# Two one-head attentions: sums of exponentials under each maximum, a logarithm in the shift row, and products by two groups of queries

## The chip, the cores and the metric

The kernel runs on one Trainium2 chip, on 8 cores. Each core computes one image of a batch of 8, with no exchange between cores. The metric is the device time in microseconds of the slowest core. PE is the matrix engine (TensorE), DVE VectorE, ACT ScalarE, POOL GpSimd, SP SyncE.

## The reference, cut to what matters

Four blocks follow one another on x of shape (8, 128, 24, 24); N = 576 pixels. The first is a small channel attention, the second a group norm with a four-head attention. The last two have what the change touches, an attention with one head of 16 channels:

```python
# block 3 (L2): weights Wq, Wk 16x128, Wv 128x128
q = einsum('mc,bcn->bmn', Wq, xf) + bq ; k = ... Wk, bk ; v = ... Wv, bv
wmat = softmax(einsum('bmi,bmj->bij', q, k), axis=-1)
x = alpha[0] * einsum('bcj,bij->bci', v, wmat) + x
# block 4 (L3): xs and xc, both bn_relu(3x3 conv of x); then
a = softmax of (q/2)·(k/2) over the second pixel, times v ; xs = gamma_sam * a + xs
xc = channel attention of xc (Gram matrix of 128x128, softmax) * gamma_cam + xc
out = 3x3 conv of concat(xs, xc), 256 -> 128 channels
```

## The kernel before, in words

One core holds its whole image in SBUF as [128 channels, 576 pixels]. PSUM is used as four pairs of banks, A to D; every use of a pair is a "use" with a count of fills (by PE) and drains (by ACT or DVE), and PE waits for a pair's drains before it fills it again. Every engine walks through the same hand-written list of steps in the same order and does its own part of each step, so an engine's queue is strictly in the order of the list: for the part that matters here the list is `_late_order()`, and `_plan()` gives each use its pair. `FILL` says how many idle matmuls of 512 columns (`warm`) PE issues ahead of a step, in a place where it would wait.

An attention n (n = 2 is block 3, n = 3 block 4) has 576 queries in five chunks: four of 128 and a tail of 64. q and k are stacked in `q_stack1` and `k_stack1` with high and low parts (64 rows) so that fp32r products keep their precision. For each chunk c:

- `max1` (top1, PE): two products of 96 rows by 288 keys give the scores of the chunk, queries on partitions. DVE (L933) takes the negated maximum of 576 numbers a partition, into `nrm1[:, c]`.
- `row1`: PE turns this column into a row (L1077, one column by 128); ACT (L701) copies it into row 96 of `q_stack1`, against a row of ones in `k_stack1`, so that the next product has the shift in it.
- `st1` (scores1, PE): five products, one per chunk of keys, each 97 rows by 128 queries, keys on partitions. ACT (L707, L710) takes the exponential into `probs1`.
- `pv1` (weighted1, PE, L1391): five fp32 products, `probs1` as weights, `vT1` with a 129th column of ones as the moving side; so the sum of the exponentials comes out as column 129. DVE takes its reciprocal (L939) and multiplies (L940).
- `yT` (transposed, PE, L1398): five fp32 transposes back to channels on partitions; DVE (`attended`, L956 and L959) adds the image. The residual is in two parts of rows, 0 to 15 after chunk 2 and 16 to 23 after chunk 4.

`vT1` (values1) is five fp32 products; ACT (L667, L670) scales them. In the attention n = 2 nothing else is there for PE to do: the direct 3x3 convolution `conv 0` (54 products, L1307) reads the attended image, in two parts of rows, `PARTS` 0 to 12 and 13 to 23. In the attention n = 3 the list puts pieces of `conv 1` between the steps: 36 products (L1330) of a Winograd convolution, the first 18 into one use of pair C, the last 18 into the next use of the same pair, which PE may take only when DVE has drained the first (`wino_sums`, L1007 and L1008, after ACT's copy, L726). After it come `ycT`, `gram`, the channel attention and `conv 2`.

Beside both attentions POOL prepares Winograd weights with two-input operations of 128x384 numbers (L554 to L567): 14 from 51.07 us on, and 13 from 79.29 us on. DVE's `batch_norms` (L900 to L902), three two-input operations on 128x2 numbers, each waiting for the one before, stand after the second `max1` of n = 2.

The list of n = 2 before, with what is inside it:

```python
order = [m[0], m[1], ("vT1", 2, 0), ("vT1", 2, 1), r[0], s[0], m[2], r[1], s[1], m[3], r[2], p[0], s[2], m[4], r[3],
         p[1], s[3], r[4], p[2], s[4], y[0], y[1], y[2], p[3], p[4], conv(0, 6), y[3], y[4], ...
```

Of the kernel before, what the change touches and what calls it, by code (L numbers as in the profile page):

```python
# [66 lines left out]
SH1, SZ1, SL1 = 4 * MID, 96, 97  # L67
# [16 lines left out]
FILL = {"load": 9, "max": 1, "stats": 6, "hn": 8, "row1": {(3, 0): 2},  # L84
        "st1": {(2, 0): 2, (2, 1): 2, (3, 0): 2}}
# [65 lines left out]

def _late_order():

    mx, row, st, pv, yT = ({n: [(kind, n, c) for c in range(NC)] for n in (2, 3)}
                           for kind in ("max1", "row1", "st1", "pv1", "yT"))
    conv = lambda which, n: ("conv", which, n)
    m, r, s, p, y = mx[2], row[2], st[2], pv[2], yT[2]
    order = [m[0], m[1], ("vT1", 2, 0), ("vT1", 2, 1), r[0], s[0], m[2], r[1], s[1], m[3], r[2], p[0], s[2], m[4], r[3],  # L160
             p[1], s[3], r[4], p[2], s[4], y[0], y[1], y[2], p[3], p[4], conv(0, 6), y[3], y[4],
             conv(0, PRODUCTS - 6 + 15), ("qk", 3, 0), conv(0, PRODUCTS - 15), conv(1, 8), ("qk", 3, 1), ("vT1", 3, 0),
             ("vT1", 3, 1), conv(1, 8)]
    m, r, s, p, y = mx[3], row[3], st[3], pv[3], yT[3]
    order += [m[0], conv(1, 2), m[1], r[0], s[0], m[2], conv(1, 4), r[1], conv(1, 4), s[1], m[3], p[0],
              r[2], conv(1, 4), s[2], m[4], p[1], r[3], conv(1, 6), s[3], p[2], r[4], y[0], y[1], s[4], p[3], ("ycT",),
              p[4], y[2], y[3], y[4], ("gram",),
              conv(2, 12), ("PcT",), conv(2, 6), ("cam_out",), conv(2, 2 * WINO_ALL - 18)]
    return order


def _plan():
# [16 lines left out]
    pairs = {("qk", 3, 0): "A", ("qk", 3, 1): "B", ("vT1", 2): "C", ("vT1", 3): "D", ("max1", 3, 1): "D", "max1": "A",
             "row1": "B", "pv1": "D", "yT": "A", "ycT": "B", "gram": "B", "PcT": "B", "cam_out": "B"}  # L190
    turns = iter("DABACABCAB")
    for s in _late_order():
        use = s if s[0] in ("qk", "max1", "row1") else s[:2]
        if use in begun or s[0] == "st1":
            continue
# [1285 lines left out]
```

## Time and profile before

| | us |
|---|---|
| median of 3 runs (111.87, 111.98, 113.1) | 111.98 |
| the profiled execution's own time | 113.15 |
| its span, core 6 (the slowest of 109.7 to 111.3) | 111.3 |
| PE busy, of the span | 103.7 (93%) |
| DVE busy | 70.7 (63%) |
| ACT busy | 55.7 (50%) |
| POOL busy | 57.3 (51%) |
| first attention: from the first `max1` to `conv 0` | 53.07 to 66.71 |
| second attention: from the first `max1` to `gram` | 79.61 to 95.66 |

The span runs from the first to the last instruction of the core; the execution's own time has some 1.85 us more around it. A row of the chain that ended last gives start and duration of a stretch of one line; "x10" counts instructions (an fp32 matmul shows as two).

### The profile page before, as it was taken

Reading aid. Unit: us, or ns where it says so; the run is one execution under the profiler, and the core shown is the slowest. Engines: PE = TensorE matmul, PEld = TensorE weight load, DVE = VectorE, ACT = ScalarE, POOL = GpSimd, SP = SyncE. Lnnn points to the kernel's source line nnn. Section 1 sums busy time; section 2 is a strip of 40 time slices with the busy share of each in tenths; the row PEclk is TensorE's granted clock in tenths of the full one; section 3 lists DMA queues with packets and bytes.
Section 4 is the critical chain, followed back from the end, with each engine's and each line's share of the span. In section 5 each row is a group of like instructions: output and inputs, shape, how many; then the busy total and the mean of one; then the engine's idle time right before and its main releaser. Section 6 shows DMA issues by size and latency. Waiting matters only on the chain.

```text
span 111.3 us, 2071 instructions; the slowest of 8 cores (109.7 to 111.3 us)
## 1 busy us (share of the span) xinstructions
PE 103.7 (93%) x735; PEld 79.5 (71%) x735; DVE 70.7 (63%) x167; ACT 55.7 (50%) x116; POOL 57.3 (51%) x61
## 2 busy tenths in 40 slices
PE   6995999799989999999999999999999999999990
PEld 2554654567766555557769889999779988689980
DVE  6572256699989753657856366916774531989951
ACT  4196531999898887005365460234543365050510
POOL 8980002099995066208999932400599991424200
PEclk9999589999999999999999999999999999999998
DMA  2789991035400000000000000000000000000002
GB/s 77 170 145 299 308 285 46 9 91 121 106 3 0 0 6 0 0 0 0 6 0 0 0 0 6 3 0 0 0 0 6 0 0 0 0 0 6 3 0 106
DMA packets 3226, 5.01 MB, mean 45 GB/s; under 512 B 1424, under 2 KB 2064, under 8 KB 3216
## 3 DMA queue, kind: packets, MB, share of 16 engines
q1 hardware_dynamic: 2928, 4.57, 15.1%
q10 hardware_dynamic: 288, 0.31, 1.4%
q8 instruction: 6, 0.10, 0.3%
q14 instruction: 4, 0.03, 0.1%
HBM read 3.70 MB, written 0.29 MB: 36 GB/s over the span
## 4 chain that ended last, share of the span: by engine, by line
PE 82%; ACT 6%; DMA 4%; DVE 2%; issue 2%; ACTq 0%; DVEq 0%
PE ps_D L1391 11%; PE ps_B L1077 10%; PE ps_C L1330 9%; PE ps_A L1077 8%; PE ps_C L1307 7%; PE ps_C L1077 7%; PE ps_D L1077 6%; PE ps_D L1330 4%; DMA wts<-weights 4%; PE ps_C L1233 3%; PE ps_B L1233 2%; PE ps_D L1136 2%; PE ps_C L1251 1%; PE ps_A L1398 1%; PE ps_B L1413 1%
## 5 line engine op out<-in xcount | busy, mean ns | idle before, releaser
L1391 PE MATMUL ps_D<-vT,probs 128*128 128x129 f32 (+1 forms) x100 | 13.2, 278 | 0.0
L1391 PEld LDWEIGHTS ps_D<-vT,probs 128*128 128x128 f32 (+1 forms) x100 | 11.8, 180 | 0.5 <-issue 0.2
L567 POOL TENSOR_TENSOR wino_l<-conv_f,wino_h 128x384 fp32r<-128x384 f32 x6 | 6.0, 1006 | 8.8 <-DVE k_stack L980 8.5
L738 ACT ACTIVATE q_stack<-probs 128x312 fp32r<-128x312 f32 x8 | 3.7, 461 | 12.4 <-DVE probs L433 12.3
L933 DVE TENSOR_REDUCE nrm<-ps_A 128x1 fp32r<-128x576 f32 (+1 forms) x7 | 5.3, 755 | 4.5 <-PE ps_A L1077 4.5
L529 POOL TENSOR_TENSOR q_stack<-pair_sums,qk_parts 32x576 fp32r<-32x576 f32 x4 | 5.6, 1404 | 4.9 <-ACT pair_sums L657 4.6
L1077 PE MATMUL ps_B<-q_stack,k_stack 97*128 97x128 f32 (+5 forms) x50 | 7.8, 277 | 0.0
L459 POOL TENSOR_TENSOR pair_sums<-probs 128x576 f32<-128x576 f32 x3 | 4.7, 1572 | 5.8 <-ACT probs L684 5.7
L1077 PEld LDWEIGHTS ps_B<-q_stack,k_stack 97*128 97x128 f32 (+3 forms) x50 | 6.0, 177 | 1.4 <-ACT q_stack L701 1.0
L707 ACT ACTIVATE probs<-ps_B 128x512 f32<-128x512 f32 (+1 forms) x8 | 4.3, 539 | 5.3 <-PE ps_B L1077 5.3
L939 DVE RECIPROCAL rec<-ps_D 128x1 f32<-128x1 f32 (+1 forms) x10 | 1.7, 166 | 7.8 <-PE ps_D L1391 7.8
L1077 PE MATMUL ps_A<-ones 128*128 128x512 bf16 x15 | 5.5, 536 | 1.1 <-DVE minus_half L812 1.1
L557 POOL TENSOR_TENSOR wino_h<-pair_sums,conv_f 128x384 fp32r<-128x384 f32 x6 | 6.1, 1011 | 0.2
L459 DVE TENSOR_TENSOR pair_sums<-probs 128x576 f32<-128x576 f32 x5 | 3.7, 771 | 3.7 <-ACT probs L684 3.7
L558 POOL TENSOR_TENSOR pair_sums<-pair_sums,conv_f 128x384 f32<-128x384 f32 x6 | 6.0, 1002 | 0.0
L567 POOL TENSOR_TENSOR wino_l<-pair_sums,wino_h 128x384 fp32r<-128x384 f32 x6 | 6.0, 1016 | 0.0
L980 DVE TENSOR_TENSOR k_stack<-probs,q_stack 128x312 fp32r<-128x312 f32 x10 | 5.1, 519 | 0.7 <-ACT q_stack L738 0.3
L513 POOL TENSOR_TENSOR rstd<-var_eps,minus_half 128x1 f32<-128x1 f32 x1 | 0.6, 568 | 8.7 <-DVE var_eps L859 8.7
L684 ACT ACTIVATE probs<-ps_D 128x576 f32<-128x576 f32 x7 | 4.6, 650 | 0.9 <-PE ps_D L1077 0.8
L1077 PEld LDWEIGHTS ps_A<-ones 128*128 128x128 bf16 x15 | 1.9, 133 | 4.1 <-issue 2.5
L1330 PE MATMUL ps_C<-q_stack,wino_l 128*128 128x288 f32 x24 | 4.7, 299 | 0.0
L1330 PE MATMUL ps_C<-q_stack,wino_h 128*128 128x288 f32 x24 | 4.7, 303 | 0.0
(296 smaller groups left out, 289.9 us busy)
## 6 DMA issues: line engine op xcount, KB each, us to landing
conv_f<-conv_w SPq DMA_DIRECT2D x4, 576.0 KB, 9.0
k_stack<-qk_parts SPq DMA_DIRECT2D x12, 72.0 KB, 2.1
wts<-weights SPq DMA_DIRECT2D x1, 461.0 KB, 5.2
probs<-x SPq DMA_DIRECT2D x1, 288.0 KB, 3.3
wts<-weights ACTq DMA_DIRECT2D x1, 208.5 KB, 4.5
out<-probs SPq DMA_DIRECT2D x1, 156.0 KB, 1.8
out<-probs SPq DMA_DIRECT2D x1, 132.0 KB, 1.8
wts<-weights SPq DMA_DIRECT2D x1, 128.0 KB, 2.4
```

Of the source, the lines that this page charges most:

```text
L459: engine.tensor_tensor(pair_sums[:, g, i, 2 * t:2 * t + 2, :], first, second, ALU.add)\
L529: g.tensor_tensor(q_stack[2 * HD:SH, h, :], q_full[own], q_hi[own].bitcast(F32), ALU.subtract)\
L557: g.tensor_tensor(wino_h[:, n, i], both, g1, op).then_inc(wino_mid_hi[n], 1)
L558: g.tensor_tensor(wino_f[n][:, i], both, g1, op).then_inc(wino_f_ready[n], 1)
L567: g.tensor_tensor(wino_l[:, n, i], whole, wino_h[:, n, i].bitcast(F32), ALU.subtract)\
L933: v.tensor_reduce(nrm1[0:rows, c:c + 1], t.ap[0:rows, :, 0:NH], AX.XY, ALU.max, negate=True)\
L980: v.tensor_tensor(wino_in_l[n][i], wino_in[n][:, i], wino_in_h[n][i].bitcast(F32), ALU.subtract)\
L1077: return mm(ap, lhsT, rhs, start=True, stop=True)
L1233: ins = mm(t.ap[h * HD:(h + 1) * HD, 0, 0:NH], vT[:, j, h * HD:(h + 1) * HD], probs[:, j, h, g * NH:(g + 1) * NH], start=products[0] == (" ...
L1307: ins = mm(part_of(t, part), (conv_l if kind == 1 else conv_h)[:, tap, :], pads["x3", "l" if kind == 2 else "h"][:, r0 + ky:r1 + ky, kx:kx ...
L1330: ins = mm(t.ap[:, use.index(i, 2) - 2, 0:NH], (wino_l if kind[0] == "l" else wino_h)[:, n, i, ky, :], (wino_in_l if kind[1] == "l" else w ...
L1391: ins = mm(pv_tile(n, c), probs1[:, j, at:at + wide], vT1[:, j, :], start=j == 0, stop=j == NC - 1)
```

## The change

Each attention now forms its softmax in another way. When DVE has the negated maximum of a chunk, ACT takes the exponential of the same PSUM tile with that column as bias, writes it back to PSUM, and has the sum accumulate into `sum1[:, c]` (step `es1`). For two groups of chunks, (0, 1) and (2, 3, 4), that is 256 and 320 queries, ACT takes the logarithm of the sums (`ln1`); DVE subtracts it from the negated maximum and splits the result into a high and a low part, three two-input operations (`sh1`, `shifts1`); PE turns these columns into two rows, and DVE copies them into rows 96 and 97 of `q_stack1` (`row1`). The exponential after `st1` is then the probability itself. `st1` now goes by group of queries and pair of key chunks (10 products of 256 or 320 columns an attention), `pv1` has `vT1` as weights and the probabilities as moving side, so that channels are on partitions: the transposes, reciprocals, multiplications and the column of ones are gone. DVE instead of ACT scales `vT1` for n = 2 (`vc1`). For n = 3 the factor 1/4 goes into the q side of the stacks. The second group of rows (11 to 23) is attended first and `PARTS` becomes 12 to 23, then 0 to 11. ACT's function table is chosen by hand once, at the start, as one that has both Exp and Ln. DVE has two more memsets at the start, POOL one less. The order of all steps is a new list.

```diff
-SH1, SZ1, SL1 = 4 * MID, 96, 97
+SH1, SZ1, SL1 = 4 * MID, 96, 98
-RESIDUAL = [(0, 16, 2), (16, H, NC - 1)]
-PARTS = [(0, 13), (13, H)]
+LATE_CHUNKS = [(0, 1), (2, 3, 4)]
+RESIDUAL = {1: (11, H), 0: (0, 11)}
+PARTS = [(12, H), (0, 12)]
-FILL = {"load": 9, "max": 1, "stats": 6, "hn": 8, "row1": {(3, 0): 2},
-        "st1": {(2, 0): 2, (2, 1): 2, (3, 0): 2}}
+FILL = {"load": 9, "max": 1, "stats": 6, "hn": 8, "row1": {(2, 0): 1, (2, 1): 1, (3, 1): 1},
+        "st1": {(2, 0, 1): 2, (2, 0, 2): 1, (3, 0, 2): 2}, "max1": {(3, 3): 3}, "vT1": {(2, 0): 2}}
+LATE = """
+max1 2 1 D, max1 2 0 A, max1 2 3 C, es1 2 1, max1 2 2 B, vT1 2 0 D, es1 2 0, ln1 2 0, sh1 2 0, max1 2 4 A,
+vT1 2 1 D, es1 2 3, es1 2 2, es1 2 4, ln1 2 1, row1 2 0 C, st1 2 0 1 C, st1 2 0 2 A, vc1 2, sh1 2 1,
+st1 2 0 0 B, row1 2 1 D, pv1 2 0 2 D, pv1 2 0 3 D, st1 2 1 2 C, st1 2 1 0 B, pv1 2 0 0 D, st1 2 1 1 C,
+pv1 2 1 4 D, pv1 2 1 1 D, pv1 2 1 0 D, pv1 2 1 3 D, pv1 2 1 2 D, pv1 2 0 4 D, pv1 2 0 1 D, conv 0 42, qk 3 0 A,
+conv 0 12, conv 1 8, qk 3 1 B, vT1 3 0 D, vT1 3 1 D, conv 1 8, max1 3 0 A, max1 3 2 D, max1 3 1 B, conv 1 7,
+es1 3 2, es1 3 1, max1 3 3 D, es1 3 0, conv 1 2, ln1 3 0, max1 3 4 B, es1 3 3, es1 3 4, conv 1 10, sh1 3 0,
+row1 3 0 D, ln1 3 1, sh1 3 1, st1 3 0 2 B, st1 3 0 1 D, row1 3 1 A, st1 3 0 0 B, conv 1 1, pv1 3 0 2 D,
+st1 3 1 1 A, st1 3 1 2 B, pv1 3 0 4 D, relu1, pv1 3 0 3 D, pv1 3 1 2 D, pv1 3 1 3 D, st1 3 1 0 B, pv1 3 1 4 D,
+pv1 3 0 0 D, ycT B, pv1 3 1 0 D, pv1 3 1 1 D, pv1 3 0 1 D, gram B, conv 2 12, PcT B, conv 2 6, cam_out B,
+conv 2 54
+"""
+            s.preload_act_table_set("natural_log_exp_and_others")
...
+            def sums1(n, c):
+                rows = CHUNKS[c][1]
+                t = wait_full(act, ("max1", n, c))
+                act.wait_ge(nrm1_ready[n], of_level("max1", n).index(("max1", n, c)) + 1)
+                s.activation(t.ap[0:rows, :, 0:NH], t.ap[0:rows, :, 0:NH], ACT.Exp, bias=nrm1[0:rows, c:c + 1],
+                             accum_out=sum1[0:rows, c:c + 1]).then_inc(t.drained, 1)
+            def logs1(n, g):
...
+                s.activation(log1[:, chunks[0]:chunks[-1] + 1], sum1[:, chunks[0]:chunks[-1] + 1], ACT.Ln)\
+                    .then_inc(log1_ready[n], 1)
...
+            def shifts1(n, g):
+                dve.wait_ge(nrm1_ready[n], max(of_level("max1", n).index(("max1", n, c)) for c in LATE_CHUNKS[g]) + 1)
+                dve.wait_ge(log1_ready[n], of_level("ln1", n).index(("ln1", n, g)) + 1)
+                of = slice(LATE_CHUNKS[g][0], LATE_CHUNKS[g][-1] + 1)
+                v.tensor_tensor(shift1_rows[:, of, 0], nrm1[:, of], log1[:, of], ALU.subtract)\
+                    .then_inc(shift1_ready[n], 1)
+                link(v.tensor_tensor(shift1[:, of], nrm1[:, of], log1[:, of], ALU.subtract))
+                dve.wait_ge(shift1_ready[n], 2 * of_level("sh1", n).index(("sh1", n, g)) + 1)
+                v.tensor_tensor(shift1_rows[:, of, 1], shift1[:, of], shift1_rows[:, of, 0].bitcast(F32),
+                                ALU.subtract).then_inc(shift1_ready[n], 1)
+            def row1(n, g):
+                t = wait_full(dve, ("row1", n, g))
+                cols = query_half(g)
+                v.tensor_copy(q_stack1[SZ1:SL1, cols], t.ap[0:2, 0, 0:cols.stop - cols.start]).then_inc(t.drained, 1)
...
-                    if step == ("max1", 2, 1):
+                    if step[1] == 2 and step == of_level("row1", 2)[-1]:
                         batch_norms()
...
+                for j in key_pair(i):
+                    k_at, rows = CHUNKS[j]
+                    ins = one(t.ap[0:rows, j % 2, 0:cols.stop - cols.start], k_stack1[0:SL1, k_at:k_at + rows],
+                              q_stack1[0:SL1, cols])
...
-                    ins = mm(pv_tile(n, c), probs1[:, j, at:at + wide], vT1[:, j, :], start=j == 0, stop=j == NC - 1)
+                wait_drained(pe, ("st1", n, g, j // 2))
+                ins = mm(y_cols(n, cols.start, cols.stop), vT1[:, j, :], probs1[:, j, cols],
+                         start=products[0] == ("pv1", n, g, j), stop=products[-1] == ("pv1", n, g, j))
```

`wino_sums(1)` stays where the list reaches 18 products of `conv 1`: before at a step of its own of two products after the first `max1` of n = 3, now inside `conv 1 7`, which follows three of them.

## Rows read from the trace of the kernel before

**Rows 1.** Cores: span, mean granted clock.

```profile
core 1: 109.7 us, clock 1.000
...
core 6: 111.3 us, clock 0.980
```

**Rows 2.** The page: the chain that ended last, by engine.

```profile
PE 82%; ACT 6%; DMA 4%; DVE 2%; issue 2%; ACTq 0%; DVEq 0%
```

**Rows 3.** Chain in order of time, first one-head attention: start us, us, what.

```profile
53.07 0.27 PE ps_D L1077 x2
...
57.25 0.72 PE ps_C L1077 x5
...
58.35 1.17 PE ps_D L1391 x10
59.52 0.46 PE ps_B L1077 x5
...
66.71 1.12 PE ps_C L1307 x6
67.83 0.31 PE ps_A L1398 x2
```

**Rows 4.** The same chain, second one-head attention.

```profile
79.61 0.27 PE ps_A L1077 x2
...
95.66 1.50 PE ps_B L1413 x10
```

**Rows 5.** The same chain, a 288-column fp32 product ahead of them.

```profile
49.67 0.48 PE ps_A L1270 x2
```

**Rows 6.** Timeline, DVE and POOL in the first attention: start us, us, engine line op.

```profile
53.44 0.76 DVE L933 TENSOR_REDUCE nrm<-ps_D 128x1 fp32r<-128x576 f32 x1 [0.45 <-PE ps_D L1077]
...
54.78 0.32 DVE L900 TENSOR_TENSOR bn_inv<-bn_rstd,wts 128x2 f32<-128x2 f32 x1
...
55.04 1.00 POOL L558 TENSOR_TENSOR pair_sums<-pair_sums,conv_f 128x384 f32<-128x384 f32 x1
...
55.13 0.92 DVE L901 TENSOR_TENSOR bn_off<-wts,bn_inv 128x2 f32<-128x2 f32 x1
...
56.09 0.16 DVE L902 TENSOR_TENSOR bn_off<-wts,bn_off 128x2 f32<-128x2 f32 x1
...
56.17 1.00 POOL L567 TENSOR_TENSOR wino_l<-conv_f,wino_h 128x384 fp32r<-128x384 f32 x1
...
59.76 0.35 DVE L940 TENSOR_SCALAR probs<-ps_D,rec 128x128 f32<-128x128 f32 x1
...
64.38 0.62 DVE L956 SCALAR_TENSOR_TENSOR x_h<-ps_A,abv,x 128x384 fp32r<-128x384 f32 x1 [0.42 <-PE ps_A L1398]
```

**Rows 7.** Timeline, DVE and POOL after the second attention.

```profile
96.10 0.48 DVE L433 TENSOR_TENSOR q_stack<-sam_f 128x312 fp32r<-128x312 f32 x1
96.14 1.95 POOL L433 TENSOR_TENSOR probs<-sam_f 128x312 f32<-128x312 f32 x2 [3.94 <-DVE sam_f L959]
96.50 1.00 DVE L433 TENSOR_TENSOR probs<-sam_f 128x312 f32<-128x312 f32 x1
```

**Rows 8.** Stretches: busy us of PE, PEld, DVE, ACT, POOL, then clock and DMA.

```profile
55.00:60.00 5.00, 4.74 (x38) 3.68 (x36) 3.10 (x7) 3.12 (x9) 4.87 (x6) 1.00 0.00 0
...
80.00:85.00 5.00, 5.00 (x39) 3.93 (x38) 3.35 (x6) 2.44 (x7) 4.92 (x6) 1.00 0.01 3
```

**Rows 9.** The same view, early in the span.

```profile
12.00:13.00 1.00, 1.00 (x4) 0.70 (x3) 0.00 (x0) 0.40 (x1) 0.00 (x0) 0.50 0.97 309
```

**Rows 10.** Timeline, ACT: an exponential that also sums its rows.

```profile
8.79 0.30 ACT L609 ACTIVATE vexp<-ps_B,ngmax 32x64 f32<-32x64 f32 x1
9.00 0.19 ACT L609 ACTIVATION_READ_ACCUMULATOR vexp<-ps_B,ngmax 32x1 f32 x1
```

**Rows 11.** Timeline, ACT: the exponential of 512 columns in the first attention.

```profile
58.01 0.60 ACT L707 ACTIVATE probs<-ps_C 128x512 f32<-128x512 f32 x1 [0.81 <-PE ps_C L1077]
```

**Rows 12.** Timeline, ACT: the only load of a function table.

```profile
1.66 1.28 ACT L598 ACT_TABLE_LOAD   x1 [1.66 <-PEq L1475]
```

More of the change, by code:

```diff
@@ L149, in _whole_use @@
     return {"pv": ("acc", *step[1:2]), "den": ("acc", *step[1:2]), "vT": ("vT",)}.get(step[0], step)
-def _late_order():
[L156 to L169, printed above, removed]
@@ L172, in _plan, with _late_use @@
+def _late_use(step):
+    return step[:2] if step[0] in ("vT1", "pv1") else step
 def _plan():
@@ L184, in _plan @@
             begun.add(use)
-    counts = {"qk": (1, 1), "vT1": (1, 2), "max1": (1, 1), "row1": (2, 3), "pv1": (NC, NC), "yT": (NC, len(RESIDUAL)),
+    counts = {"qk": (1, 1), "vT1": (1, 2), "max1": (1, 1), "row1": (1, 1), "st1": (1, 1), "pv1": (2, len(RESIDUAL)),
               "ycT": (1, 2), "gram": (1, 1), "PcT": (1, 1), "cam_out": (2, 2)}
[L189 to L194, printed above, removed]
+    steps, pairs = _late_order()
+    for s in steps:
+        use = s[:2] if s[0] == "conv" else _late_use(s)
+        if use in begun or s[0] != "conv" and use not in pairs:
             continue
@@ L203, in _plan @@
         else:
-            in_turn = s[0] in ("max1", "row1") and s[1] == 2
-            plan.append((use, next(turns) if in_turn else pairs.get(use) or pairs[s[0]], *counts[s[0]]))
+            plan.append((use, pairs[use], *counts[s[0]]))
     return plan
@@ new lines, in logs1, with exps1 @@
+            def logs1(n, g):
+                chunks = LATE_CHUNKS[g]
+                for c in chunks:
+                    wait_drained(act, ("max1", n, c))
+                act.wait_ge(stack1_set, STACK1_SET)
+                s.activation(log1[:, chunks[0]:chunks[-1] + 1], sum1[:, chunks[0]:chunks[-1] + 1], ACT.Ln)\
+                    .then_inc(log1_ready[n], 1)
+            def exps1(n, g, i):
+                of = key_pair(i)
+                rows = CHUNKS[of[-1]][1]
+                t = wait_full(act, ("st1", n, g, i))
+                cols = query_half(g)
+                s.activation(probs1[0:rows, of[0]:of[-1] + 1, cols], t.ap[0:rows, 0:len(of), 0:cols.stop - cols.start],
+                             ACT.Exp).then_inc(t.drained, 1)
@@ L1425, in mixed @@
                     one(part_of(t, part), cprobT[:], points(xc, part)).then_inc(t.full, 1)
-            for step in _late_order():
-                {"max1": top1, "vT1": values1, "row1": row1, "st1": scores1, "pv1": weighted1, "yT": transposed, "qk": qk,
-                 "conv": conv, "ycT": channels, "gram": gram, "PcT": channel_probs, "cam_out": mixed}[step[0]](*step[1:])
+            for step in late_order:
+                if step[0] not in ("es1", "ln1", "sh1", "vc1", "relu1"):
+                    {"max1": top1, "vT1": values1, "row1": row1, "st1": scores1, "pv1": weighted1, "qk": qk,
+                     "conv": conv, "ycT": channels, "gram": gram, "PcT": channel_probs, "cam_out": mixed}[step[0]](*step[1:])
 def _pack(inputs):
```

233 lines of the change are left out of this document (124 added, 109 removed).

## The prediction

> **What bounds the kernel now.** I read the cores first: core 6 is the slowest, core 1 is 1.6 us shorter, and the difference is a short stretch at the lower clock level [rows 1, 9]. Then the chain that ended last: 82% of it is PE, so a stage is short or long as PE's queue is [rows 2]. Then the same chain in order of time, to find both attentions in it. The reader is to see PE rows that follow one another almost without a stall. The first attention runs from its first maximum's product at 53.07 us to the first product of conv 0 at 66.71 us, and two late transposes (0.31 us) still stand inside conv 0: 13.95 us in all [rows 3]. The second runs from 79.61 us to gram at 95.66 us, 16.05 us with 20 products of conv 1 in it [rows 4]. Last I read the timelines of DVE and ACT for single durations, and POOL's beside them. POOL is not on the chain at all, and it is busy for 4.87 of 5 us in the middle of the first attention and 4.92 of 5 in the second [rows 8]. That matters here, since the change puts new DVE operations beside it.
>
> **What PE saves.** Scores: before, five products took 0.46 us when PE came to them without a wait, and 0.72 us when it had waited (0.26 us from a wait's end to the first result) [rows 3]; five such groups are 2.3 us. After, ten products of 256 or 320 columns, 2880 columns; two of 288 take 0.27 us [rows 3], so 1.35 us. Products with vT1: before 5 x 1.17 = 5.85 us [rows 3]; after 2880 fp32 columns at 0.48 us per 288 [rows 5], 4.8 us. Transposes: five at 0.31 us for two [rows 3], 0.8 us, to nothing. Maxima, rows and vT1 stay. That is 2.8 us an attention and 5.6 us in all. If PE were fed as before, the kernel would gain 5%. It isn't, because the first product of a group of queries now waits for a longer chain through ACT and DVE.
>
> **The new links of the chain.** es1: an exponential with a sum reads its accumulator 0.21 us after the start at 64 columns [rows 10]. The slope is that between 512 and 64 columns, (0.60 - 0.30)/448, with the first end from a row of another form [rows 10, 11]; I take 0.83 ns a column, since the bias costs some of the 0.30. At 576 columns the read begins at 0.64 and ends at 0.83 us, and the next instruction can start at 0.74. ln1: small, 0.2 us, between the 0.19 of the smallest ACT row and the 0.30 [rows 10]. row1's copy on DVE: 0.35 us at 128 columns and 0.62 at 384 [rows 6], so 0.49 at 256 and 0.55 at 320. vc1: by the same slope 1.0 us on DVE. Exponentials of 256, 512 and 640 columns: 0.38, 0.60, 0.71 us [rows 11] and that slope.
>
> **The three operations of sh1** decide the case. Each is a subtraction of a few numbers a partition, with both inputs in SBUF. Alone such an operation takes 0.16 us (L902). But L900 and L901 are the same kind and take 0.32 and 0.92 us [rows 6]. The reader is to compare ends: L901 starts at 55.13, POOL's operation runs 55.04 to 56.04, L901 ends at 56.05. The other seven cores show the same. L902 finds POOL in a pause, 56.04 to 56.17, and is free of it. So a DVE operation with two SBUF inputs waits until the POOL operation under way has ended. And the next one, issued back to back, loses to POOL's next: at 96.50 the second L433 takes 1.00 us, the first, issued before POOL's, 0.48 [rows 7].
>
> The Trainium skill, "SBUF — State Buffer", section "Who interferes with whom", says that a VectorE instruction with two SBUF inputs contends with a GpSimd instruction that reads SBUF, and that the second one to issue blocks until the first has finished. The rows agree, 0.92 against 0.16 us; by this rule the second subtraction waits as well, and without it a reader who takes L902's 0.16 us gets the faster rival below.
>
> A triple costs: first operation 0 to 0.96 us by phase, the second 0.97, the third (it waits for the second, so it finds POOL's next one begun) 0.97: about 2.0 us as the phases fall, 1.9 at least and 2.9 at most; without any wait 0.45. There are four triples, all while POOL is busy: its work starts when the accumulators are drained (n = 2) and when the last low input is made (n = 3), both of which move with the rest.
>
> **First attention, walked through.** DVE starts the maxima at 53.44 [rows 6], four at 0.68 (a start-to-start of the 0.76 us rows), free at 56.15. ACT: es1 of chunks 1 and 0 done 55.72, ln1 55.96. First triple 56.1 to 58.1 (POOL's ends by its present phase: 57.13 and 58.10). Queued behind it on DVE: the reduction of chunk 4, 58.1 to 58.9, with es1 on ACT to 59.7 and ln1 to 60.0; row1's copy to 59.3; vc1 to 60.3. Second triple 60.25 to 62.1. PE turns the second group (0.26 from the wait, 0.18 itself) by 62.6, DVE copies to 63.15, and until then PE has only the first group: three score products and two of pv1. From 62.6 PE is full: 0.86 (pv1), 0.44, 0.43, 0.31 (scores and pv1), then five pv1 products of 320 columns at 0.53: 67.3. DVE adds the residual (0.54), PE's wait 0.26, and conv 0 starts at 68.2. Before, 66.71 + 0.31 = 67.02. Lost: 1.2 us. With 0.45 us a triple the same walk ends at 65.6: 1.4 us gained.
>
> **Second attention.** Conv 1's 19th product waits for wino_sums, which DVE now reaches only after three reductions: 0.30 + 3 x 0.68 + 0.83 + 0.26 = 3.45 us after the first maximum's product, while PE's work until there is 3 x 0.27 + 2 x 0.13 = 1.07. So PE stands for 2.4 us: that alone takes most of the 2.8 us saved. Then 5 products of conv 1 (0.66), fill (0.65), the last two maxima (0.54) and 12 more of conv 1 (1.57) end at 6.9 us. DVE's last two reductions end at 6.5, the first triple runs 6.4 to 8.45, the turn and copy to 9.4, the second triple to 11.4, its turn to 11.85. From there PE has 0.24 + 0.13 (scores, conv 1) and, with one short wait of 0.07, ten pv1 products (4.8), three more groups of scores (0.73) and ycT with its wait (0.62): gram at 18.45 us. Before: 16.05. Lost: 2.4 us. With 0.45 us a triple it would be 15.7: 0.35 gained. Beside that end stand ACT's relu and last exponential, which end ahead of ycT, and DVE's residuals and first Winograd input (1.0 us), which end within gram's 1.5 us [rows 4], as before.
>
> **Costed at nothing:** both 288-column parts against 312 and 264 (the sum is the same), the constants for n = 3, the memsets at the start (PE is on idle matmuls until the loads land), the missing column of ones, batch_norms (now 63.1 to 65.2, by 67.3 nobody waits for it; if the cover went, 0 to 1 us), and everything from gram on.
>
> **Sum.** 1.2 + 2.4 = 3.6 us. The profiled execution would go from 113.15 to 116.75. It is 1.2 us above the median of 111.98, mostly the stretch at half clock ahead of the attentions [rows 9], which the change doesn't touch; so the median should go to 115.5.
>
> **Rivals.**
> (a) *The triples don't wait* (three small operations slip in between POOL's). For it: L902's 0.16 us. Against it: L901, on every core. Then 1.4 + 0.35 = 1.75 us are gained: 110.2. The point from which it decides: each 0.1 us of a triple costs 0.4 us of the whole, since all four are in the chain, and the kernel breaks even at 1.1 us a triple.
> (b) *Only the second subtraction slips in behind the first*, 1.5 us a triple, 0.5 less in each of four: 113.5. For it: it is issued 0.06 us after the first. Against it: the pair at 96.50.
> (c) *The clock falls as well.* In both walks PE has a stretch of some 5 us with under a third of it at work (57.2 to 62.4, and 8 to 12 us after the second's start). Early in the span such a stretch ended with the clock at 0.5 of full, that is 1.2 of 2.4 GHz, for over 3 us on the slowest core, and not on core 1 [rows 1, 9], 1.6 us of difference. Together: 117.1.
> (d) *ACT swaps function tables.* If the table chosen once didn't serve both Exp and Ln, each attention would have four swaps at 1.28 us [rows 12], all in the chain: 115.5 + 8 x 1.28 = 125.7. The Trainium skill, "ScalarE: Activation LUTs", section "What ACT_TABLE_LOAD costs", gives 2.66 us for a switch with its drain, by which it would be 136.8; the trace shows the load alone, at 1.28. The diff selects one table by name ahead of everything, so this is unlikely.
>
> **How the numbers follow.** Likeliest, 0.48: 115.5, with 114.2 to 117.0 as its own range (a first wait more or less in each triple, 0.5 of the steps hidden). (c) 0.10, (b) 0.15, (a) 0.25, (d) 0.02. A difference of 1% is 1.1 us, about what a measurement of this kernel can tell from no change. Slower by more: all of the likeliest, (c), (d) and two thirds of (b), 0.70. Within 1%: a third of (b) and a little of (a), 0.08. Faster: the rest of (a), 0.22. The range reaches from the middle of (a), 110.2, to the upper part of (c), 117.8.
>
> **What would show it.** In the profile after: rows of the three subtractions of some 0.9 to 1.0 us each, ending where a POOL row ends; PE stretches of 1 to 2 us without work ahead of both row1 of each attention; a PE wait of 2.4 us for wino_sums; conv 0 starting near 68.2 on core 6's time, gram some 18.5 us after the first maximum of n = 3; one table load. Subtractions of 0.16 us would make the forecast wrong at once, and so would a conv 0 that starts before 66.

## The result, and the profile after

The change makes the kernel slower: 121.16 us (median of 4 runs, 120.88 to 122.53) against 112.54 us for the kernel before in the same call, a ratio of 1.074 with a 95% interval of 1.065 to 1.084. (Ratios here and below leave disturbed runs out, so they need not be the quotient of the medians.) The direction was forecast; 115.5 us and the end of the range, 117.8, were not enough.

The profiled execution took 120.89 us. In the list of the cores (span, mean granted clock) the reader is to see two things against [rows 1]: no core is left at 1.000, and the core with the lowest clock is the slowest.

```profile
core 1: 119.1 us, clock 0.955
core 2: 115.6 us, clock 0.985
core 3: 115.6 us, clock 0.985
core 4: 114.8 us, clock 0.982
```

The chain that ended last, by engine, had 82% of PE and 2% of DVE [rows 2]:

```profile
PE 62%; DVE 20%; ACT 7%; issue 4%; DMA 4%; ACTq 0%; DVEq 0%
```

Four marks in PE's timeline cut the span into stages: the first maximum of n = 2, the start of conv 0, the first maximum of n = 3, gram. (Before, two transposes stand inside conv 0; the first stage ends here where conv 0 begins, and the second has them.) On cores whose clock stays up the first three stages agree within 0.05 us, with one exception (13.81 us in the first stage of core 1 before), and the last within 0.4. So each of the first three can be compared with that of another kernel to a few hundredths, which the whole time can't:

| us | first maximum n = 2 to conv 0 | conv 0 to first maximum n = 3 | that to gram | gram to the end |
|---|---|---|---|---|
| before | 13.93 | 12.81 | 16.15 | 15.7 to 16.0 |
| after, core 3 | 16.33 | 13.12 | 18.79 | 16.16 |
| after, core 1 (slowest) | 19.08 | 13.11 | 19.75 | 16.09 |
| after, core 0 | 16.34 | 13.10 | 21.32 | 16.12 |

**The subtractions.** The timeline of DVE and POOL on core 1, first triple and second:

```profile
54.53 0.99 POOL L600 TENSOR_TENSOR wino_l<-conv_f,wino_h 128x384 fp32r<-128x384 f32 x1
54.54 1.00 DVE L990 TENSOR_TENSOR shift_rows<-nrm,log 128x2 fp32r<-128x2 f32 x1
55.47 0.15 DVE L992 TENSOR_TENSOR shift<-nrm,log 128x2 f32<-128x2 f32 x1
55.49 1.98 POOL L600 TENSOR_TENSOR wino_l<-pair_sums,wino_h 128x384 fp32r<-128x384 f32 x2
55.65 0.86 DVE L994 TENSOR_TENSOR shift_rows<-shift,shift_rows 128x2 fp32r<-128x2 f32 x1
...
58.59 0.82 DVE L990 TENSOR_TENSOR shift_rows<-nrm,log 128x3 fp32r<-128x3 f32 x1
59.33 0.15 DVE L992 TENSOR_TENSOR shift<-nrm,log 128x3 f32<-128x3 f32 x1
59.52 0.96 DVE L994 TENSOR_TENSOR shift_rows<-shift,shift_rows 128x3 fp32r<-128x3 f32 x1
```

L990 ends where POOL's operation ends. L992 then starts at 55.47, 0.02 us ahead of POOL's next (55.49), and is free; L994, which must wait for L992's result, finds that one begun and waits it out. So of three operations two wait. The two triples still take 1.97 and 1.89 us, since the first operation of each happened to come early in one of POOL's. In n = 3 on core 3 the two span 1.2 and 1.9 us.

The second operation isn't always free. Of the 32 triples of this execution (four on each core) it is free in 28 and waits in 4, and two of the four are core 1's in n = 3. Here is the last one, 2.91 us long:

```profile
92.98 1.02 POOL L600 TENSOR_TENSOR wino_l<-pair_sums,wino_h 128x384 fp32r<-128x384 f32 x1
93.01 1.01 DVE L990 TENSOR_TENSOR shift_rows<-nrm,log 128x3 fp32r<-128x3 f32 x1
93.94 1.03 DVE L992 TENSOR_TENSOR shift<-nrm,log 128x3 f32<-128x3 f32 x1
93.95 1.00 POOL L600 TENSOR_TENSOR wino_l<-pair_sums,wino_h 128x384 fp32r<-128x384 f32 x1
94.90 1.00 POOL L600 TENSOR_TENSOR wino_l<-conv_f,wino_h 128x384 fp32r<-128x384 f32 x1
95.00 0.92 DVE L994 TENSOR_TENSOR shift_rows<-shift,shift_rows 128x3 fp32r<-128x3 f32 x1
```

L992's recorded start is again ahead of POOL's next, by 0.01 us, and it waits all the same. In the four triples the lead is 0.011 to 0.019 us, in 14 that are free it is 0.012 to 0.022: recorded starts this close don't tell who comes first.

**The clock.** Windows of core 1 in the first attention (length, then busy us of PE, PEld, DVE, ACT, POOL, clock):

```profile
55.00:60.00 5.00, 2.94 (x17) 1.54 (x15) 4.87 (x10) 3.26 (x10) 4.92 (x6) 1.00 0.00 0
60.00:62.00 2.00, 0.69 (x4) 0.37 (x5) 1.36 (x3) 0.00 (x0) 2.00 (x3) 0.64 0.00 0
62.00:64.00 2.00, 2.00 (x6) 1.53 (x7) 1.47 (x3) 0.00 (x0) 1.33 (x2) 0.50 0.00 0
54.45:61.45 7.00, 3.62 (x22) 2.00 (x21) 6.35 (x12) 3.26 (x10) 6.92 (x8) 1.00 0.00 0
```

The last row is of core 0, whose clock stayed up there: its stretch has the same distance from the first mark as 55.00 to 62.00 us has on core 1. Core 1 went to 0.50 of full, 1.2 of 2.4 GHz, from about 60.6 to 67.4 us; PE was at work for 3.6 of the 7 us from 55 to 62. Core 0's PE was at work for 3.6 of 7 us as well, so this stretch alone doesn't say which core loses its clock. What the lower clock does to a product is seen in PE's timeline, core 1 first, then core 3:

```profile
60.53 0.51 PE L1147 MATMUL ps_D<-ident_r,shift_rows 128*2 128x128 f32 x3 [1.18 <-DVE shift_rows L994]
61.83 2.05 PE L1469 MATMUL ps_D<-probs,vT 128*128 128x256 f32 x4 [0.78 <-DVE q_stack L1000]
```

```profile
60.64 0.40 PE L1147 MATMUL ps_D<-ident_r,shift_rows 128*2 128x128 f32 x3 [1.18 <-DVE shift_rows L994]
61.82 1.10 PE L1469 MATMUL ps_D<-probs,vT 128*128 128x256 f32 x4 [0.78 <-DVE q_stack L1000]
...
83.99 0.67 PE L1400 MATMUL ps_C<-q_stack,wino_h 128*128 128x288 f32 x3 [2.11 <-DVE pair_sums L1074]
```

Three cores (1, 5, 6) lose clock in the first attention and all eight in the second. The same rows show a wait I hadn't seen: `pv1` begins 0.78 us late, because `row1 2 1` and `pv1 2` both use pair D, and PE may not write D before DVE has copied the row out. And PE's wait for `wino_sums` is there, 2.11 us.

**Between the attentions and behind them.** The chain in order of time, core 1:

```profile
73.15 1.02 DVE probs L466
74.17 0.02 issue
74.19 0.09 ACT q_stack L781
74.28 0.28 issue
74.56 1.75 ACT wino_h L659 x4
76.31 0.49 ACT probs L764
76.80 0.14 issue
76.94 0.72 PE ps_A L1147 x2
...
102.78 0.88 DVE sam_f L1031 x2
103.65 0.02 issue
103.67 0.48 DVE q_stack L466
104.16 0.94 DVE probs L466
105.09 0.02 issue
105.12 0.47 ACT q_stack L781
105.59 0.04 issue
105.64 1.05 PE ps_C L1400 x6
```

ACT's rounding of the taps (L659, 1.75 us) now stands behind a wait for DVE's Winograd input (L781) and ahead of the ReLU (L764) that the next scores need. And both halves of the second residual come after the last `pv1`, so conv 2's seventh product waits for two additions, one Winograd input and its rounding (0.18 us of waiting on core 3).

### The profile page after: what moved, and what is told of

Read it like the earlier page. It is cut to its first block, busy times and chain, and to the rows that moved or that the text cites. A ratio compares the mean times of both kernels' runs of the same rounds, so it can differ in the third digit from the quotient of the medians.

```text
span 119.1 us, 1901 instructions; the slowest of 8 cores (114.8 to 119.1 us)
## 1 busy us (share of the span) xinstructions
PE 103.0 (87%) x640; PEld 75.5 (63%) x640; DVE 77.1 (65%) x169; ACT 60.5 (51%) x120; POOL 57.3 (48%) x60
## 4 chain that ended last, share of the span: by engine, by line
PE 62%; DVE 20%; ACT 7%; issue 4%; DMA 4%; ACTq 0%; DVEq 0%
PE ps_D L1469 9%; PE ps_D L1147 8%; PE ps_A L1147 7%; PE ps_C L1400 7%; PE ps_B L1147 6%; PE ps_C L1147 6%; DVE nrm L982 5%; PE ps_D L1400 4%; DMA wts<-weights 4%; DVE shift_rows L990 3%; PE ps_C L1303 3%; DVE shift_rows L994 2%; PE ps_B L1303 2%; ACT k_stack L639 2%; DVE shift L992 2%
## 5 line engine op out<-in xcount | busy, mean ns | idle before, releaser
L1469 PE MATMUL ps_D<-probs,vT 128*128 128x256 f32 (+1 forms) x40 | 13.1, 468 | 0.8 <-DVE q_stack L1000 0.8
L781 ACT ACTIVATE q_stack<-probs 128x312 fp32r<-128x312 f32 x8 | 3.7, 462 | 13.6 <-DVE probs L466 13.5
L1469 PEld LDWEIGHTS ps_D<-probs,vT 128*128 128x128 f32 x40 | 8.4, 224 | 3.1 <-DVE q_stack L1000 0.9
L1147 PE MATMUL ps_A<-ones 128*128 128x512 bf16 x17 | 6.3, 514 | 1.1 <-DVE minus_half L853 1.1
L466 POOL TENSOR_TENSOR probs<-x_f 128x312 f32<-128x312 f32 x2 | 1.9, 976 | 8.6 <-DVE x_f L1024 8.6
L1400 PEld LDWEIGHTS ps_C<-q_stack,wino_h 128*128 128x128 f32 x24 | 3.9, 206 | 2.9 <-DVE pair_sums L1074 2.3
L466 POOL TENSOR_TENSOR probs<-sam_f 128x312 f32<-128x312 f32 x2 | 2.0, 992 | 7.8 <-DVE sam_f L1031 7.8
L753 ACT ACTIVATE probs<-ps_B 128x512 f32<-128x512 f32 (+3 forms) x6 | 3.4, 564 | 4.6 <-PE ps_B L1147 4.5
L1147 PE MATMUL ps_B<-q_stack,k_stack 98*128 98x288 f32 (+5 forms) x20 | 5.4, 342 | 0.1
L1400 PE MATMUL ps_C<-k_stack,wino_h 128*128 128x288 f32 x21 | 5.0, 323 | 0.0
L1024 DVE SCALAR_TENSOR_TENSOR x_h<-ps_D,abv,x 128x312 fp32r<-128x312 f32 (+1 forms) x2 | 1.0, 516 | 6.0 <-PE ps_D L1469 6.0
```

Of the source, the lines that this page charges most:

```text
L1147: return mm(ap, lhsT, rhs, start=True, stop=True)
L1400: ins = mm(t.ap[:, use.index(i, 2) - 2, 0:NH], (wino_l if kind[0] == "l" else wino_h)[:, n, i, ky, :], (wino_in_l if kind[1] == "l" else w ...
L1469: ins = mm(y_cols(n, cols.start, cols.stop), vT1[:, j, :], probs1[:, j, cols], start=products[0] == ("pv1", n, g, j), stop=products[-1] == ...
```

## The experiments

Each ratio is against runs of the kernel before in the same call, with its 95% interval. The stages named are those of the table above, at full clock unless said, and come from each run's one profiled execution.

**e1: POOL without reads.** It leaves out the Winograd weights: POOL's 27 operations write constants in their place, so DVE's subtractions and their code stay as they are.

```diff
-                g.tensor_tensor(both, g0, g2, ALU.add).then_inc(wino_sum[n], 1)
+                g.memset(both, 0.25).then_inc(wino_sum[n], 1)
```

> The changed kernel with POOL's 27 Winograd weight operations beside the two attentions turned into memsets of the same tiles: POOL writes SBUF but reads nothing, so what it leaves out is the weights of the Winograd convolutions, and nothing else. Theory P (the shift subtractions wait for POOL operations that read SBUF, and these waits are most of the loss): every row of the three subtractions falls to some 0.16 us, both attentions lose 1.3 to 1.5 us for each of their two triples, PE's stretches without work get shorter, the half-clock stretches get fewer, and the kernel comes to 113 to 115.5 us, some 6 us under the changed kernel's 121. Theory C (the loss is mainly the clock, which falls by PE's other waits; the subtractions are covered by something else): rows may fall to 0.16 us, but the time stays above 118.5 us.

Measured: 114.62 us, 1.0076 [1.0013, 1.0138]. DVE on core 3:

```profile
53.80 0.42 POOL L591 MEMSET pair_sums<- 128x384 f32 x1
53.86 0.16 DVE L989 TENSOR_TENSOR shift_rows<-nrm,log 128x2 fp32r<-128x2 f32 x1
53.94 0.15 DVE L991 TENSOR_TENSOR shift<-nrm,log 128x2 f32<-128x2 f32 x1
54.13 0.16 DVE L993 TENSOR_TENSOR shift_rows<-shift,shift_rows 128x2 fp32r<-128x2 f32 x1
```

A triple takes 0.43 us with POOL's memset beside it. The stages are 13.94, 13.11 and 15.86 us: the waits cost 2.4 us in the first attention and 1.0 in the second, and the rest of the 6% that comes back goes with the clock. A memset is also shorter than what it stands for (0.42 against 1.00 us), but the first two subtractions run within it without waiting, and e5 takes waits away with POOL's work kept. Five cores still lose clock in the second attention (17.1 to 17.4 us there).

**e2: the sums of conv 1 earlier.** Two products of conv 1 move ahead of the second and third maximum, so that DVE makes `wino_sums` after one reduction.

```diff
-max1 3 0 A, max1 3 2 D, max1 3 1 B, conv 1 7,
+max1 3 0 A, conv 1 2, max1 3 2 D, max1 3 1 B, conv 1 5,
```

> The changed kernel with conv 1 7 split into conv 1 2 (after the first maximum of n = 3) and conv 1 5 (after the third), so that DVE reaches wino_sums after one reduction and PE's 2.1 us without work ahead of the 19th product is gone. Theory P: that wait is real but the next thing is late anyway (the first triple of n = 3 starts when the reductions are done), so the time falls by 0.5 to 1.5 us plus what the clock gives back in the second attention, where every core was at half clock for about 3.3 us: 118 to 120.5 us. Theory C: the half-clock stretch that begins some 3 us after this wait disappears on most cores and the time falls by 2.5 us or more, to 118.5 or less.

Measured: 118.49 us, 1.0491 [1.0383, 1.0599]. PE's wait falls from 2.11 to 0.83 us, and the second attention is 16.85 us on seven of eight cores, with their clock up. That is 1.95 us less than after. But e3 shows 16.86 us with the wait of 2.11 us still in it: the wait itself costs nothing, since PE stands later for the shift rows anyway (1.26 us in e2 where e3 has 0.80). What it cost was the clock, which seven cores keep here and none kept after the change.

**e3: the row on another pair.**

```diff
-row1 2 1 D,
+row1 2 1 B,
```

> The changed kernel with row1 2 1 on pair B instead of D. pv1 of n = 2 is on D too, so before it could not begin until DVE had copied the second row out of D (0.8 us of PE without work in front of the first vT1 product, which the prediction had PE use). Theory (the missed wait on pair D): PE starts the two vT1 products right after the turn, 0.7 to 0.9 us earlier, and the first attention gets 0.5 to 0.9 us shorter: 120 to 120.8 us. Rival (PE waits for the exponentials of the second group anyway): under 0.2 us.

Measured: 120.75 us, 118.69 to 122.46, without a ratio. The whole time decides nothing; the first stage does: 15.52 us in place of 16.33 on the six cores with full clock there, so the wait for pair D cost 0.81. Core 5 lost clock in both attentions, and with a span of 119.1 us it sets the time.

**e4: idle matmuls in the waits.** Three to nine idle products ahead of the rows, no wait taken away.

```diff
-"row1": {(2, 0): 1, (2, 1): 1, (3, 1): 1}
+"row1": {(2, 0): 4, (2, 1): 6, (3, 0): 3, (3, 1): 9}
```

> The changed kernel with more idle matmuls ahead of the four row1 steps (4, 6, 3 and 9 in place of 1, 1, 0 and 1), where PE has nothing to do while DVE makes the shifts. No wait is removed. Theory C (the clock is a large part, and it follows PE's stretches with little work): the half-clock stretches of the second half of each attention go on most cores, the slowest core gains 2 to 3.5 us, and the time is 117.5 to 119.5 us. Theory P alone (clock counts for little): 120.5 us or more, since the chain through DVE is as long as it was.

Measured: 119.48 us, 1.0546 [1.0446, 1.0646]. No core loses clock in the first attention (16.35 us on all eight). In the second four keep it, at 17.94 us, 1.1 more than e3's 16.86 since the idle products reach past the waits, and still 0.9 less than after. More work for PE made the kernel some 2% faster (1.0546 against 1.0742, with intervals that just touch; the stages are clearer): the clock is a cost of its own.

**e5: the logarithm as a scalar.** Each subtraction takes the logarithm as a per-partition operand, one chunk at a time; POOL's work stays.

```diff
-                v.tensor_tensor(shift1_rows[:, of, 0], nrm1[:, of], log1[:, of], ALU.subtract)\
-                    .then_inc(shift1_ready[n], 1)
+                for c in LATE_CHUNKS[g]:
+                    ins = v.tensor_scalar(shift1_rows[:, c, 0:1], nrm1[:, c:c + 1], log1[:, c:c + 1], None, ALU.subtract)
+                ins.then_inc(shift1_ready[n], 1)
```

> The changed kernel, POOL as it was, but each shift subtraction is done a chunk at a time with the logarithm as a per-partition scalar operand: one tensor input from SBUF instead of two, 6 or 9 small operations in place of 3. Theory P, in the form that it is the second tensor input that waits for POOL: rows of 0.15 to 0.2 us, starting some 0.07 us apart, a triple of 0.6 to 0.8 us, and a time of 114 to 116 us. Rival (any small DVE operation that reads only SBUF waits for POOL, or these take a mode that does): rows of 0.8 us or more stay, one for each place where POOL begins an operation, and the time is 120 us or more.

Measured: 115.42 us, 1.0224 [1.0161, 1.0287]. Core 3, each row the two chunks of a group:

```profile
53.80 1.00 POOL L600 TENSOR_TENSOR wino_l<-conv_f,wino_h 128x384 fp32r<-128x384 f32 x1
```

```profile
53.81 0.34 DVE L991 TENSOR_SCALAR shift_rows<-nrm,log 128x1 fp32r<-128x1 f32 x2
54.07 0.33 DVE L994 TENSOR_SCALAR shift<-nrm,log 128x1 f32<-128x1 f32 x2
54.43 0.33 DVE L998 TENSOR_SCALAR shift_rows<-shift,shift_rows 128x1 fp32r<-128x1 f32 x2
```

POOL's operation began 0.01 us ahead of the first and ran to 54.80, and nothing waited. The triple takes 0.95 us in place of 1.97, and one of three chunks 1.31 us in n = 3; the first stage is 14.73 us.

**e6, e7, e8: together.** e6 is e5 with e2 and e3, e7 is e1 with e2 and e3 (and leaves out the Winograd weights as well), e8 is e6 with a few idle products and with the last products of n = 3's second group ahead of two of the first group (`pv1 3 1 0` ahead of `ycT`), so that the first half of the residual could begin sooner.

> Scalar operand, wino_sums early and row1 2 1 on pair B together: the output is the reference's. If the three causes add (7 us of port waits with the clock that goes with them, of 8.5; PE's wait for wino_sums; the wait on pair D), this is 1 to 2 us under the kernel before: 110 to 111.5 us. If the saved PE time of 5.6 us is lost in ACT's longer chain in any case, it stays at 112 to 114 us.

> The memset version (POOL reads nothing; the Winograd weights are left out) with wino_sums early and row1 2 1 on pair B. It is the bound for what is left without any wait for POOL. Theory P: the same as the scalar-operand version with these two edits within 0.7 us, at 110 to 111.5 us. If the scalar form costs something by its number of operations, this one is 1 us or more below it.

> The version with scalar operand, early wino_sums and row on pair B, and also idle matmuls of 3 and 3 ahead of row1 (2,1) and (3,1), 1 ahead of (3,0), and the last products of the second group of n = 3 moved ahead of two of the first group, so that DVE can add the first residual 0.9 us earlier. Tail theory: after gram the second Winograd product of conv 2 waited for DVE's chain of residuals and inputs, 0.6 us longer than before the change; that goes, and the clock holds on all cores: 0.5 to 1 us under the version without these two. If the tail is covered by gram and the clock held already, no difference.

Measured: e6 114.33 us, 1.0120 [1.0057, 1.0183]; e7 113.26 us, 0.9986 [0.9936, 1.0036]; e8 114.34 us, 1.0134 [1.0074, 1.0195]. e6's stages are 14.15, 13.11 and 16.35 us, e7's 14.11, 13.11 and 15.40. For e6 and e7 110 to 111.5 us had been expected: both missed. So with no subtraction waiting for POOL and two orders mended (e7) the change is where it started: PE's 5.6 us are gone into waits. In the second attention e6 is 0.95 us above e7: its triples take 0.93 and 1.31 us there, e7's 0.41 and 0.43. e8 gained nothing. Its idle products lengthen the first attention (14.57), and the new order makes PE wait for an exponential (0.71 us of ACT in the chain), 16.74 us to gram, while the last part stays at 15.9 to 16.2.

**e9, e10, e11: the taps early.** ACT rounds the taps at the end of the first attention's first half, where it has nothing else; on top of e6 (e9), with idle products as well (e10), and with e3 alone on the changed kernel (e11).

```diff
                 elif ends_half(step) and halves_done(step) == 2:
+                    if step[1] == 2:
+                        for n in (1, 2):
+                            round_taps(n)
                     round_inputs(step[1] - 2, WINO[1:2])
...
-                    if not any(done):
-                        for n in (1, 2):
-                            round_taps(n)
```

> e6_scalar_sums_pair (subtractions with the logarithm as a per-partition operand, the last 7 products of conv 1's first stretch split, row1 2 1 on pair B; ratio 1.012) with one more edit: ScalarE's four roundings of the 3x3 taps (wino_h, 1.75 us) go to the end of the first attention's first half, where ScalarE has no work for 6 us, and no longer stand ahead of relu(0, part 0). Theory Q (ScalarE's order is one of the costs left): relu(0, part 0) starts 1.2 to 1.8 us earlier after conv 0's part, conv 0's start to the first maximum of n=3 takes 12.6 to 12.8 us in place of 13.1 to 13.3, and the ratio falls by 0.003 to 0.005, to 1.007 to 1.009. Rival: the end of the wait is set by the rounding of the Winograd inputs (they come from VectorE) and by TensorE's own work in front of qk 3 0; then the stretch keeps its 13.1 us, and the ratio its 1.012.

> The kernel of e9_taps_early with idle matmuls ahead of the shift rows (1, 3, 1 and 3 of 576 columns in place of 1, 1, 0 and 1). Theory Q with the clock: the waits for the rows stay, the granted clock is 1.0 or within 0.005 of it on all eight cores, and the time is that of e9_taps_early less 0.2 to 0.5 us (two cores of e6_scalar_sums_pair were below 1.0). Rival: the extra matmuls reach into the waits and the row turns start later: the ratio is the same or 0.002 to 0.004 higher than e9's.

> The changed kernel with two waits that I had overlooked taken out and nothing else: row1 2 1 on pair B (pv1 no longer waits for VectorE's copy of the row) and ScalarE's roundings of the taps at the end of the first attention's first half, with VectorE's subtractions as they are and POOL's work as it is. Theory P: the two are worth 0.8 and 0.5 us, and with the first the first attention has 0.8 us less of idle TensorE, from 1.0742 to 1.060 to 1.064. Rival 1 (the lost clock hides them): the stretch at 1.2 GHz of the first attention remains, or moves, and the ratio is 1.067 to 1.075. Rival 2: the clock comes back with the shorter wait in most cores, and the ratio is below 1.055.

Measured: e9 113.34 us, 1.0044 [1.0000, 1.0088]; e10 113.48 us, 1.0047 [0.9997, 1.0096]; e11 118.32 us, without a ratio (before 113.2). ACT in e9, core 3:

```profile
62.76 1.75 ACT L659 ACTIVATE wino_h<-conv_f 128x384 fp32r<-128x384 f32 x4
69.53 0.46 ACT L781 ACTIVATE q_stack<-probs 128x312 fp32r<-128x312 f32 x1 [5.02 <-DVE probs L466]
69.90 0.58 ACT L764 ACTIVATE probs<-ps_C,bn_off,bn_inv 128x288 f32<-128x288 f32 x1
```

The middle stage is 12.30 us on every core of all three, 0.8 less than after and 0.5 less than before: more than I expected. In its profiled execution e10 has every core at 0.997 or above where e9 has four near 0.985; over the twelve executions of each, 9 of 96 core clocks are at 0.985 or below in e10 and 49 of 96 in e9. Yet it isn't faster: the idle products (of 512 columns, not 576) cost 0.43 us on all cores (14.58 us in the first stage). e11 has 15.51, 12.30 and 16.86 us where its clock held; five of its cores lost some of it in the second attention (17.8 to 18.8 us), and cores 0 and 6 in the first (18.52 and 16.70). The quotient of the medians is 1.045, below the 1.060 to 1.064 expected of the two waits alone; how much of that the clock gave back isn't settled by six executions of 116.9 to 121.1 us.

**e12: another order in the second attention**, on top of e9. The sums of chunks 0 and 1, all that the first shift row needs, come first on ACT; in e9 chunk 2 is ahead of both.

```diff
-max1 3 0 A, conv 1 2, max1 3 2 D, max1 3 1 B, conv 1 5,
-es1 3 2, es1 3 1, max1 3 3 D, es1 3 0, conv 1 2, ln1 3 0, max1 3 4 B, es1 3 3, es1 3 4, conv 1 10, sh1 3 0,
-row1 3 0 D, ln1 3 1, sh1 3 1, st1 3 0 2 B, st1 3 0 1 D, row1 3 1 A, st1 3 0 0 B, conv 1 1, pv1 3 0 2 D,
+max1 3 0 A, conv 1 2, max1 3 1 B, max1 3 2 D,
+es1 3 0, max1 3 3 A, conv 1 7, es1 3 1, ln1 3 0, sh1 3 0, max1 3 4 B, es1 3 2, conv 1 7,
+es1 3 3, row1 3 0 D, es1 3 4, ln1 3 1, sh1 3 1, st1 3 0 1 A, conv 1 3, st1 3 0 2 B, conv 1 1, pv1 3 0 2 D, row1 3 1 A, st1 3 0 0 B, pv1 3 0 3 D,
```

> e9_taps_early (ratio 1.0044) with another order in the second attention: the sums of chunks 0 and 1, which alone the first shift row needs, come first on ScalarE (in e9 chunk 2 is ahead of them), the fourth maximum's scores go to pair A, which is free first, and the products of conv 1 are spread anew. In e9 on core 3 TensorE was without work for 0.83, 0.66, 0.59 and 0.54 us between the first maximum and the second shift row, and idle matmuls filled another 0.9. Theory R (what is left of the loss is the chain maximum, exponential, logarithm, subtraction, turn in front of each group's scores): the first shift row of n=3 is turned at 5.5 us after the first maximum's scores begin, not at 7.2, the stretch from those scores to the gram matrix is 15.3 to 15.8 us in place of 16.36, and the ratio is 0.994 to 1.000. Rival: TensorE's own work fills the stretch and the idle moves behind the exponentials: 16.2 to 16.6 us, ratio 1.003 to 1.007.

Measured: 113.13 us where the kernel before had 113.46; the ratio is 0.9875 [0.9775, 0.9975]. PE's timeline, e9 (core 3) and e12 (core 5), from the first maximum's scores to the first turned row:

```profile
77.80 0.43 PE L1152 MATMUL ps_A<-k_stack,q_stack 96*128 96x288 f32 x2
...
84.99 0.28 PE L1152 MATMUL ps_D<-ident_r,shift_rows 128*2 128x128 f32 x2 [0.59 <-DVE shift_rows L998]
```

```profile
77.98 0.43 PE L1152 MATMUL ps_A<-k_stack,q_stack 96*128 96x288 f32 x2
...
83.25 0.28 PE L1152 MATMUL ps_D<-ident_r,shift_rows 128*2 128x128 f32 x2
```

5.27 us in place of 7.19, and gram comes 15.60 us after the first maximum on all eight cores, 0.75 sooner than in e9 and 0.55 sooner than before. The cores that kept their clock have spans of 108.8 to 109.5 us, against 109.7 to 110.2 before: some 0.7 us. (The others lost it ahead of the attentions, as core 6 did before.) I trust this 0.6% more than the ratio, which rests on only two of the six executions (111.30 and 112.26); the quotient of all medians is 0.997. The gain over the kernel before is seen in the stages and not settled by the whole time. It is the only version whose stages, added up, are clearly shorter than before.

## Why the prediction missed

**Where the 9.4 us of core 1 went.** Against core 1 before (109.7 us, full clock) the stages have +5.27, +0.30, +3.61 and +0.28 us. With no clock lost they would have +2.40 (core 3; 0.1 more against core 1's own 13.81), +0.30, +0.71 (16.86 in e3) and about +0.3: 3.7 us. The other 5.6 us go with the clock: 19.08 - 16.33 = 2.75 and 19.75 - 16.86 = 2.89. Of the 2.89, 1.74 are one triple: the second of n = 3 takes 2.91 us on core 1 and 1.17 on the four cores of e3 that kept their clock, and from its end to gram both take 7.1 us. On every core of these two kernels' executions that lost clock in n = 3 it takes 1.89 us or more. So a lost clock is paid in part as a longer wait for POOL, which the subtractions then meet in another phase; that the clock is what moves them is argued, not shown.

**The step that failed is rival (c)**, *the clock falls as well*, which the sum left out. I saw the condition, PE under a third at work for some 5 us in both walks, and gave it 0.10 and 1.6 us for both together. It happened on all eight cores, and cost 1.9 us at least (18.80 against 16.86, the second attention alone) and 5.6 on the slowest. The price of one stretch was about right: the one of [rows 9] lasts 3.4 us and had cost 1.6, and cores 5 and 6, with 3.4 us at half clock in the first attention, lose 1.55 and 1.60 us there. What was wrong is how often it comes and how long it lasts: core 1 has 6.8 us of it in the first attention and 3.4 in the second, with the longer triple on top. And eight cores draw eight times: a loss that a core has now and then, the slowest of eight has nearly always.

**Right only by luck: the sum at full clock.** 3.6 us were forecast and 3.7 are measured, but the terms differ. First attention with its transposes: 1.2 forecast, 2.1 measured; conv 0 to the next maximum: nothing, 0.6; second attention: 2.4, 0.7; from gram on: nothing, 0.3.

**The subtractions** were the right cause of the first attention's loss. Without POOL's reads all 2.4 us of it are gone (e1), with POOL's work kept and another form of subtraction 1.6 (e5), and the rows look as L901 did [rows 6]. "The second subtraction waits as well" holds in 4 of 32 triples only, so rival (b)'s mechanism is the usual one, though not its price of 1.5 us: the two of the first attention take 1.97 and 1.89 us, near the 2.0 forecast, because the first and the third wait. In the second attention they take 1.2 and 1.9 on core 3, and 1.56 and 2.91 on core 1, where 2.0 was forecast for each. At 96.50 [rows 7] the first of the pair took 0.48 us, and POOL's operation had begun at 96.14, well ahead of the second.

The Trainium skill, "SBUF — State Buffer", section "Who interferes with whom", says that the instruction issued second is the one that waits. The trace agrees where the starts are well apart: in 14 triples the second subtraction starts 0.13 us or more ahead of POOL's next and is free. Where they are 0.01 to 0.02 us apart it is free 14 times and waits 4 times, and the recorded starts don't show the order of issue. I had applied the rule without looking at starts at all.

**First attention.** The chain's 53.07 us stands at 52.71 in core 6's timeline, the mark used here. From there the forecast has the second triple's end at 62.1 - 52.71 = 9.39 us and conv 0 at 68.2 - 52.71 = 15.49. On core 1 the triple ends 60.48 - 51.07 = 9.41 us after its mark: the walk is right to there. Conv 0 starts at 16.33, and in e3, with the row on another pair, at 15.52. So what the walk missed is that `pv1` shares pair D with the second row, 0.81 us.

**Second attention:** forecast 18.45 us, measured 18.80, right for a wrong reason. At full clock it is 16.86. The walk had PE's wait for `wino_sums` (forecast 2.4, measured 2.11) and 2.0 us for each triple; the second row's turn ends 10.24 us after the first maximum in e3, where the walk had 11.85. The difference in the stage, 1.6 us, was hidden by 1.94 us that came with the lost clock, which wasn't in the sum. That the wait for the sums "alone takes most of the 2.8 us saved" is wrong: e2 against e3 shows that it costs nothing at full clock.

**Costed at nothing, wrongly:** ACT's rounding of the taps. The middle stage should have lost the two transposes (12.81 - 0.31 = 12.50 us) and has 13.11; with the taps early it has 12.30. And "everything from gram on" costs 0.3 us. The late halves of the residual may be behind it, but this isn't shown: PE waits 0.18 us for them on core 3, and e8, meant to start the first half sooner, keeps e6's last stage.

**As forecast:** PE's saving of 2.8 us an attention as far as the idle time shows it: in e1 the first attention takes 13.94 us as before although PE has that much less to do, and in e9 PE stands 2.42 us there in three waits beside idle products. One load of a function table, so (d) didn't happen. (a) would have been 110.2 us, and e7, with its condition met and two orders mended, has 113.3. Its walk put conv 0 at 65.6 - 52.71 = 12.9 us, where e1 has 13.94 with 0.78 us of wait for pair D in it, and e7 14.11 with the row on pair B, where it waits for ACT's exponential instead (0.84 us in e7 as in e9). So the walks left out the waits for a free pair. The second attention it had right: 15.7 us, 15.86 in e1. The break-even of (a), 1.1 us a triple, is wrong as well: e5's triples take 0.95 to 1.31 us, and its stages at full clock still add up to 1.9 us more than before. (By the two walks themselves 1.55 us of each of four triples are worth 5.35 us, so 0.35 us for each 0.1, and the break-even is 0.96.)

## What to carry to other kernels

A saving on the busiest engine is worth what the chain in front of it lets it keep: count the links (here reduction, exponential, logarithm, three subtractions, turn, copy) before the products saved, and order them so that the first group's links come first (e12: 1.9 us sooner, 0.75 us kept). When a walk shows the matrix engine waiting, price the clock as part of that wait on the slowest of all cores, not as a rare extra. Small two-input SBUF operations of DVE beside a busy POOL belong in a form with a per-partition operand, and a wait is judged by stage marks at full clock, since a whole time mixes it with what the clock did.

## What the runs showed of the hardware

A DVE subtraction with a per-partition scalar in SBUF ran beside POOL's two-input operation without a wait (0.33 us for two, e5), where the two-tensor form of the same numbers took up to 1.00. Of two such operations that DVE issues back to back, the second mostly got in ahead of POOL's next (0.15 us, L992, in 28 of 32 triples after the change) and in four waited it out (1.03 to 1.05 us), with recorded starts that don't tell the two cases apart. A POOL memset didn't hold two-tensor subtractions up (0.15 to 0.16 us, e1). A stretch of 3.4 us at half clock cost 1.55 to 1.6 us in the first attention (cores 5 and 6), one of 6.8 us 2.75 (core 1). Idle products kept the clock up through waits of the same length in the profiled executions, on all eight cores in the first attention of e4 and in both of e10, and cost what they reach past a wait: 1.1 us in e4's second attention, 0.43 us in e10's first. An exponential of 576 columns with sums, from PSUM to PSUM, took 0.71 us and its read 0.19, the next starting 0.73 us after the first (core 3 of the changed kernel, at 52.77 us).
